# A third bank for a shared sum, rows turned ahead of its last quarter, shorter routing, results added on GpSimd, and a new order of the attention stage

## The diff under test

The shared sum of batch 2 gets bank 7, so the sums lie in banks 0, 6 and 7, and `second` no longer waits for the sum before to be added; instead the first two `down` wait for the sums in their banks. The first expert rows are turned (`turn_first`) after three quarters of batch 2's sum, as soon as batch 0's sum has been read. Routing: the logits' two parts are summed by one reduction, `q_last` is folded into new per-batch constants `base` and `thr`, and both choices are multiplied and reduced in one pair of operations; `next_blocks` has one operation more. At the end POOL adds both result rows of batches 0 and 2, DVE those of batch 1 and, after the shared sum, those of batch 3; the stores go in the order 1, 0, 2, 3, 4. In the last batch `logits`, `rank_rows`, `turn_out` and the shared matmuls stand in another order. The lists of all engines inside `batch` are reordered for every batch. The diff leaves out the other declarations and the reordering of DVE's, POOL's and ACT's lists inside `batch`, which has the same operations; the beginning of PE's is shown.

```diff
@@ -227,7 +229,7 @@
 
         Q_, M_, KS_, ST_, O_, T_ = 0, 1, 2, 4, 6, 7
 
-        AB_, SUM_ = 2, (0, 6)
+        AB_, SUM_ = 2, (0, 6, 7)
 
@@ -352,8 +354,10 @@
                 sp.wait_ge(returned[r], (RUN - r + RO - 1) // RO * 16)
             for i in range(B - 1, len(PIECES)):
                 load_results(i)
-            for i, (t, count) in enumerate(PIECES):
-                sp.wait_ge(out_done, i + 1)
+            for i, done, count in ((1, out_done, 1), (0, pool_added, 1), (2, pool_added, 2), (3, out_done, 2),
+                                   (4, out_done, 3)):
+                sp.wait_ge(done, count)
+                t, count = PIECES[i]
                 sp.dma_start(out[:, t:t + count, :], xs[:, t:t + count, :]).then_inc(stored, 16)
             sp.wait_ge(zeroed, 16)
             sp.wait_ge(stored, 16 * len(PIECES))
@@ -428,9 +432,8 @@
 
                 tiles = slice(QT * b, QT * b + QT)
                 dve.wait_ge(lgt_mm, b + 1)
-                parts = ps[:, M_, 0:2 * QT * NE].rearrange("p (t a e) -> p t a e", a=2, e=NE)
-                link(dve.tensor_copy(lg[:, tiles, :], parts[:, :, 0, :]))
-                dve.tensor_tensor(lg[:, tiles, :], parts[:, :, 1, :], lg[:, tiles, :], ALU.add).then_inc(lg_done, 1)
+                parts = ps[:, M_, 0:2 * QT * NE].rearrange("p (t a e) -> p t e a", a=2, e=NE)
+                dve.tensor_reduce(lg[:, tiles, :], parts, AX.X, ALU.add).then_inc(lg_done, 1)
 
             def pick(b, step):
 
@@ -448,12 +451,12 @@
                     link(dve.tensor_copy(choice[:, :, :], place[:, :, 0:2]))
                 elif step == 2:
                     ids = cst[:, C_TILE:C_TILE + NE].unsqueeze(1).to_broadcast([P, QT, NE])
-                    for k, one in enumerate((one1, one2)):
-                        last = dve.tensor_tensor(one[:, cols, :], choice[:, :, k:k + 1].to_broadcast([P, QT, NE]), ids,
+                    for k in range(2):
+                        last = dve.tensor_tensor(one[:, k, cols, :], choice[:, :, k:k + 1].to_broadcast([P, QT, NE]), ids,
                                                  ALU.is_equal)
                     link(last)
                 else:
-                    dve.tensor_tensor(sel[:, cols, :], one1[:, cols, :], one2[:, cols, :], ALU.add).then_inc(sel_done, 1)
+                    dve.tensor_tensor(sel[:, cols, :], one[:, 0, cols, :], one[:, 1, cols, :], ALU.add).then_inc(sel_done, 1)
                     dve.tensor_tensor(m2[:, cols].unsqueeze(2), top[:, :, 1:2], top[:, :, 0:1], ALU.subtract).then_inc(ex_in, 1)
 
             def gates(b):
@@ -470,11 +473,11 @@
 
                 tiles = slice(QT * b, QT * b + QT)
                 if step == 0:
-                    dve.wait_ge(routing_set, 6)
+                    dve.wait_ge(routing_set, 8)
                     dve.wait_ge(rank_mm, b + 1)
                     link(dve.tensor_tensor(cum[:, b + 1, :], ps[:, M_, QT * NE:QT * NE + NE], cum[:, b, :], ALU.add))
                     dve.tensor_tensor(rank[:, :, :], ps[:, M_, 0:QT * NE].rearrange("p (t e) -> p t e", e=NE),
-                                      per_row(cum[:, b, :]), ALU.add).then_inc(rank_read, 1)
+                                      per_row(base[:, b, :]), ALU.add).then_inc(rank_read, 1)
                 elif step == 1:
                     link(dve.tensor_scalar(full_up[:, :], cum[:, b + 1, :], 1.0, float(P - 1), ALU.max, ALU.add))
                     link(dve.tensor_scalar(full_up[:, :], full_up[:, :], 7, None, ALU.logical_shift_right))
@@ -489,22 +492,25 @@
                     link(dve.tensor_tensor(q_new[:, b, :], end[:, b, :], nb[:, b + 1, :], ALU.subtract))
                 elif step == 3:
                     link(dve.tensor_tensor(q_jump[:, b, :], q_new[:, b, :], q_last[:, b, :], ALU.subtract))
-                    link(dve.tensor_tensor(piece[:, :, :], piece[:, :, :], per_row(q_jump[:, b, :]), ALU.mult))
-                    link(dve.tensor_tensor(piece[:, :, :], piece[:, :, :], per_row(q_last[:, b, :]), ALU.add))
-                    link(dve.scalar_tensor_tensor(out=rank[:, :, :], in0=piece[:, :, :], scalar=float(P),
-                                                  in1=rank[:, :, :], op0=ALU.mult, op1=ALU.add))
+                    link(dve.scalar_tensor_tensor(out=piece[:, :, :], in0=piece[:, :, :], scalar=float(P),
+                                                  in1=per_row(q_jump[:, b, :]), op0=ALU.mult, op1=ALU.mult))
+                    link(dve.tensor_tensor(rank[:, :, :], piece[:, :, :], rank[:, :, :], ALU.add))
                 else:
-                    for k, one in enumerate((one1, one2)):
-                        link(dve.tensor_tensor(scr2[:, tiles, :], one[:, tiles, :], rank[:, :, :], ALU.mult))
-                        link(dve.tensor_reduce(slot_f[:, k, tiles], scr2[:, tiles, :], AX.X, ALU.add))
+                    link(dve.tensor_tensor(scr2[:, :, :, :], one[:, :, tiles, :],
+                                           rank[:, :, :].unsqueeze(1).to_broadcast([P, 2, QT, NE]), ALU.mult))
+                    link(dve.tensor_reduce(slot_f[:, :, tiles], scr2[:, :, :, :], AX.X, ALU.add))
                     dve.tensor_copy(slot[:, :, tiles], slot_f[:, :, tiles]).then_inc(slots_done, 1)
 
             def next_blocks(b):
 
-                dve.tensor_scalar(thr[:, b + 1, :], nb[:, b + 1, :], float(P), None, ALU.mult)
+                dve.tensor_scalar(kept[:, :], nb[:, b + 1, :], float(P), None, ALU.mult)
                 link(dve.scalar_tensor_tensor(out=q_step[:, :], in0=delta[:, b, :], scalar=0.0, in1=q_jump[:, b, :],
                                               op0=ALU.is_gt, op1=ALU.mult))
                 link(dve.tensor_tensor(q_last[:, b + 1, :], q_last[:, b, :], q_step[:, :], ALU.add))
+                for v, part in ((base, cum[:, b + 1, :]), (thr, kept[:, :])):
+                    last = dve.scalar_tensor_tensor(out=v[:, b + 1, :], in0=q_last[:, b + 1, :], scalar=float(P),
+                                                    in1=part, op0=ALU.mult, op1=ALU.add)
+                link(last)
 
             def tile_experts():
 
@@ -719,11 +723,11 @@
                     gates(b - 1)
                     slots(b - 1, 0)
                     slots(b - 1, 1)
-                    slots(b - 1, 2)
-                    slots(b - 1, 3)
                 if b == 0:
                     low_block(3)
                 if last:
+                    slots(b - 1, 2)
+                    slots(b - 1, 3)
                     slots(b - 1, 4)
                     next_blocks(b - 1)
 
@@ -759,7 +763,7 @@
             def add_shared(c):
                 dve.wait_ge(w2_mm, QT * c + QT)
                 rows = xs[:, QT * c:QT * c + QT, :]
-                dve.tensor_tensor(rows, ps[:, SUM_[c % 2], :].rearrange("p (q d) -> p q d", q=QT), rows,
+                dve.tensor_tensor(rows, ps[:, SUM_[c], :].rearrange("p (q d) -> p q d", q=QT), rows,
                                   ALU.add).then_inc(x2_done, 1)
 
             def publish_tiles():
@@ -777,7 +781,6 @@
             batch_norm(last, 0)
             linear_half(3)
             batch_low(last, 0)
-            linear_half(4)
             read_logits(last)
             pick(last, 0)
             pick(last, 1)
@@ -789,16 +792,17 @@
             slots(last, 2)
             slots(last, 3)
             slots(last, 4)
+            linear_half(4)
             linear_half(5)
             linear_half(6)
+            linear_half(7)
             tile_experts()
-            linear_half(7)
+            add_shared(0)
             linear_half(8)
             publish_tiles()
+            add_shared(1)
             linear_half(9)
-            add_shared(0)
             linear_half(10)
-            add_shared(1)
             linear_half(11)
             add_shared(2)
 
@@ -843,26 +847,29 @@
                     meta(n // 4 + 1)
 
 
-            def add_results(i):
+            def add_results(i, k):
 
                 t, count = PIECES[i]
                 dve.wait_ge(ld_r[i], 16)
                 rows = xs[:, t:t + count, :]
-                link(dve.tensor_tensor(rows, rows, xo[:, t:t + count, 0, :], ALU.add))
-                return dve.tensor_tensor(rows, rows, xo[:, t:t + count, 1, :], ALU.add)
-
-            for c in range(B - 1):
-                linear_half(EARLY + c)
-                add_results(c).then_inc(out_done, 1)
-            linear_half(EARLY + B - 1)
+                return dve.tensor_tensor(rows, rows, xo[:, t:t + count, k, :], ALU.add)
+
+            linear_half(EARLY)
+            linear_half(EARLY + 1)
+            add_results(1, 0).then_inc(first_added, 1)
+            linear_half(EARLY + 2)
+            dve.wait_ge(first_added, 1)
+            add_results(1, 1).then_inc(out_done, 1)
+            linear_half(EARLY + 3)
             for i in range(B - 1, len(PIECES)):
-                link(add_results(i))
                 t, count = PIECES[i]
                 q = t % QT
                 dve.wait_ge(w2_mm, QT * (B - 1) + q + count)
```

(214 more changed lines are left out.)

105 lines of the change are left out of this document (38 added, 67 removed).

## What the kernel has to compute

```python
x = x + attention(layernorm(x), ctx, ctx, Wq, bq, Wk, bk, Wv, bv, Wo, bo, mask)   # 16 heads, 154 keys
xf = layernorm(x)
logits = xf @ Wg                                     # 16 experts, top 2 by row
gates = softmax over the two chosen logits
y = sum over e of (silu(xf @ W1[e] + b1[e]) * (xf @ W11[e] + b11[e]) @ W2[e] + b2[e]) * gates[:, e]
z = silu(xf @ Ws1 + bs1) * (xf @ Ws11 + bs11) @ Ws2 + bs2      # the shared part, 512 hidden
return x + y + z
```

## Baseline

| what | value |
|---|---|
| median of 3 runs | 272.49 us (271.0 to 272.62) |
| time of the profiled execution | 272.06 us |
| its span in the profile | 270.3 us |
| PE busy | 250.0 us (92%) |
| DVE busy | 199.9 us (74%) |
| POOL busy | 157.0 us (58%) |
| ACT busy | 152.3 us (56%) |
| the chain that ended last, by engine | PE 72%, DVE 15%, ACT 4%, issue 4%, POOL 2%, DMA 2% |

### One profiled run, no edit

How to read it: one execution, slowest core, us unless ns; L and a number is a source line. 1 busy time by engine, 2 the same in 40 slices (tenths; PEclk the granted TensorE clock), 3 DMA queues, 4 the chain that set the end, 5 groups by cost and what they waited for, 6 DMA issues and landing times.

```text
span 270.3 us, 5756 instructions
## 1 busy us (share of the span) xinstructions
PE 250.0 (92%) x1661; PEld 194.1 (72%) x1661; DVE 199.9 (74%) x697; ACT 152.3 (56%) x356; POOL 157.0 (58%) x260
## 2 busy tenths in 40 slices
PE   7979899999999998999998679787999999999894
PEld 7856466576666666565655559677999999999884
DVE  2898768577777879889878766751677788777876
ACT  2636799787758777586767332321555545455340
POOL 3597854347971775888267770550366676666630
PEclk9999999999999999999999998999999999999999
DMA  6999991680009794010001110177559689594655
GB/s 185 384 356 395 396 409 63 65 90 2 0 0 143 253 393 154 21 55 8 1 9 52 51 39 10 32 245 208 160 146 297 206 262 306 155 287 162 172 178 197
DMA packets 28494, 44.24 MB, mean 164 GB/s; under 512 B 2752, under 2 KB 16064, under 8 KB 28464
## 3 DMA queue, kind: packets, MB, share of 16 engines
q1 hardware_dynamic: 21808, 36.57, 40.5%
q0 software_dynamic: 6656, 7.31, 12.6%
HBM read 27.05 MB, written 14.73 MB: 155 GB/s over the span
## 4 chain that ended last, share of the span: by engine, by line
PE 72%; DVE 15%; ACT 4%; issue 4%; POOL 2%; DMA 2%; DVEq 0%; ACTq 0%; POOLq 0%
PE ps L1719 8%; PE ps L1725 8%; PE ps L1736 8%; PE ps L1357 7%; PE ps L1383 6%; PE ps L1394 5%; PE ps L1398 4%; PE ps L1300 4%; PE ps L1634 4%; PE ps L1302 3%; PE ps L1301 3%; PE ps L1355 3%; PE ps L1381 2%; PE ps L1705 2%; DVE mpad L600 2%
## 5 line engine op out<-in xcount | busy, mean ns | idle before, releaser
L600 DVE TENSOR_REDUCE mpad<-ps 128x2 f32<-128x312 f32 x128 | 55.6, 475 | 18.4 <-PE ps L1357 18.2
L1058 POOL DMA_INDIRECT result_rows<-yo,dest x47 | 44.9, 955 | 34.3 <-DVE yo L833 33.7
L1125 ACT ACTIVATE pf<-ps 128x512 f32<-128x512 f32 x80 | 45.8, 594 | 17.1 <-PE ps L1383 9.8
L939 POOL DMA_INDIRECT slot_rows<-xr,slot x32 | 31.2, 975 | 20.3 <-DVE slot L500 11.2
L874 POOL TENSOR_SCALAR ks<-k_stack,cst 128x160 fp32r<-128x160 f32 x64 | 29.9, 479 | 21.5 <-DVE k_stack L572 21.4
L1357 PE MATMUL ps<-ks,qs 96*128 96x312 f32 x128 | 40.3, 380 | 1.1 <-DVE mpad L600 0.9
L1383 PE MATMUL ps<-qs,ks 128*128 128x512 f32 x64 | 31.7, 519 | 0.5 <-ACT pf L1125 0.5
L1285 ACT ACTIVATE e_s<-ps,wu 128x128 f32<-128x128 f32 x62 | 19.4, 363 | 21.8 <-PE ps L1719 21.8
L1357 PEld LDWEIGHTS ps<-ks,qs 96*128 96x128 f32 x128 | 24.1, 194 | 9.7 <-issue 5.4
L1736 PE MATMUL ps<-wd,e_h 128*128 (+1 forms) x188 | 28.6, 276 | 0.7 <-DVE yo L833 0.7
L1736 PEld LDWEIGHTS ps<-wd,e_h 128*128 128x128 f32 x188 | 24.7, 192 | 0.9 <-issue 0.9
(11 more groups left out here) (197 smaller groups left out, 581.2 us busy)
## 6 DMA issues: line engine op xcount, KB each, us to landing
wu<-w_biased SPq DMA_DIRECT2D x31, 322.0 KB, 3.7
wr<-w_up SPq DMA_DIRECT2D x1, 5152.0 KB, 25.4
w_biased<-wr SPq DMA_DIRECT2D x1, 5152.0 KB, 15.7
slot_rows<-zero SPq DMA_DIRECT2D x1, 3120.0 KB, 27.4
xg<-slot_rows SPq DMA_DIRECT2D x12, 260.0 KB
wd<-w_down SPq DMA_DIRECT2D x1, 2048.0 KB, 12.3
xo<-result_rows SPq DMA_DIRECT2D x3, 512.0 KB, 6.7
xs<-bor POOLq DMA_DIRECT2D x1, 1024.0 KB, 11.3
```

The costliest lines, as they stand in the source:

```text
L600: dve.tensor_reduce(mpad[:, m % 2, step // 2 * 2 + i, 2 * a:2 * a + 2], ps[:, KS_ + i, 0:2 * SKM].rearrange("p (c k) -> p c k", c=2), AX.X ...
L939: pool.indirect_dma_start(out=slot_dram[:, :], out_offset=bass.IndirectOffsetOnAxis(ap=slot[:, k, t:t + 1], axis=0), in_=xr[k][:, t, :], i ...
L1058: pool.indirect_dma_start(out=result_dram[:, :], out_offset=bass.IndirectOffsetOnAxis(ap=dest[:, n:n + 1], axis=0), in_=yo[:, n % RO, :], ...
L1125: act.activation(pf[:, n % RP, :], ps[:, ST_ + n % 2, :], ACT.Exp, scale=DK ** -0.5).then_inc(exp_done, 1)
```

## Forecast, written ahead of the run

PE and DVE were taken to set attention's pace in turns, PE to be busy through the experts; gains of 3.1 + 0.5 + 1 + 0.7 + 1 = 6.3 us gave about 266.2 us, predicted as 266.5, range 262.5 to 271.5.

## Measured

Faster: a run takes 0.58% less time than it did.

The changed kernel took 270.25 us (median of 20 runs, 268.39 to 273.31), the kernel before 272.04 us in the same rounds. The ratio is 0.9942 with a 95% interval of 0.992 to 0.9963: faster, by 0.6% (1.8 us), where 6 us were forecast. Two disturbed executions of the changed kernel are left out of the ratio. The profiled execution took 269.14 us with a span of 267.3 us; that of the kernel before had 272.06 and 270.3 us.

The account below looks back on a forecast made before the run.

Parts of the forecast that it names:

- The term for the end of the kernel: At the kernel's end, two adds and two waits leave DVE's last steps for POOL: only 0.7 us counted as gain.
- The sum for the part ahead of it: Gains before the kernel's end: 3.1 us for PE's waits, 0.5 routing, 1 last batch, 1 attention lists.
- The step that failed: At the end, POOL's four adds take 6.4 us and end just before DVE does; gain counted as 0.7 us.
- three waits of PE: Between attention and experts, PE's waits for a hidden half, batch 2's sum and the turned rows' copy vanish: 3.1 us.
- the shorter routing: Saves some 1 us of DVE's chain, mostly under PE's work, so 0.5 us counted.
- the last batch's earlier output turn and logits: In the last batch, turning the output and computing logits earlier gives about 1 us more.
- the new attention lists: Inside attention, the previous batch's projection, norm and logits come earlier and waits spread: 1 us over several batches, poorly known.
- the first three terms: Before the experts: 3.1 us for PE's three waits, 0.5 for routing, 1 for the last batch's output turn and logits.
- The strongest way to be slower: In attention, a reordered list stalls PE behind DVE or ACT, 2.5 us in each of four batches: 276 us; slower 0.09.

## Looking back

### Why the forecast of 266.5 us was wrong in size

The forecast was 266.5 us with a range of 262.5 to 271.5 us, and faster by over 1% at 0.74. The time, 270.25 us, lies in the range, but the gain is 0.6%, 1.8 us of the 6.0 us forecast. The direction was right. The term for the end of the kernel had the wrong sign, and that is the main cause. The sum for the part ahead of it came out right, but its terms did not.

**The main cause: the adds moved to POOL delay POOL's drain, which closes the program.** At the last expert matmul the changed kernel was 5.6 us ahead, at the end of the span 3.0 us. Its stores were in at 264.9 us, but the drain of POOL ended at 267.1 us, and no engine finishes before it. With the whole old end put back, DVE adding everything, the kernel took 267.37 us instead of 270.25, and was the fastest one measured. With the new end alone in the kernel before, it took 274.89 us instead of 272.15, a ratio of 1.0085 (1.0056 to 1.0113). The two agree: the new end costs 2.7 to 2.9 us by medians, 2.0 to 2.3 us by the ratios to the kernel before, and 2.2 to 2.6 us in the traces, from the last expert matmul to the end.

**What the drain follows.** In all seven traces it ended 6.7 us after POOL's last instruction: in the kernel before after a scatter that ended at 259.95 us (266.6), in the changed one after an add at 260.4 (267.1), with POOL adding one batch only at 257.8 (264.4), with no POOL adds at 254.0 (260.7). A memset of 0.10 us on POOL that waited for DVE's last add, put into the kernel with the old end, moved it to 271.2 us; that kernel took 272.59 us, 5.2 us more than without the memset, of which 4.7 us lie behind the last expert matmul. All seven kernels scatter rows by POOL; whether its drain is this long without that was not run. In the kernel before this drain was 3.2 us short of mattering (266.6 against 269.8 us). The Trainium skill ("VectorE: DVE Perf Modes", section "The DRAIN you can't avoid") speaks of drains of about 12 ns, constant on all five engines, that belong to a program's preamble and postamble. In this case's traces that fits SP's closing drain (13 ns). Those of DVE, ScalarE and PE are recorded from the start of the last work and end within about 0.1 us of its end; POOL's ends 6.7 us behind it. The measurement decides.

**The step that failed.** It was "they are 4 x 1.6 = 6.4 us and end just before DVE does, so I count only 0.7": a gain of 0.7 us from moving adds to POOL, which turned out as a loss of 2.6 us in the profiled pair (5.6 us ahead, then 3.0). The adds' own price was nearly right: they took 1.30, 1.63, 1.72 and 1.27 us, 5.9 us together, and ended 2.5 us before DVE. But an engine that ends before DVE was taken to be free of the end. The forecast looked at the chain of waits, which closes with DVE's adds and the store, and that chain shows no closing drain: in the changed profile it still ends in DVE's add at 262.5 us, 4.8 us before the span does. The 2.2 us between the stores' landing and the end of the changed kernel's span were the sign.

**Even without the drain the new end gains nothing.** From the last down matmul's start to the moment SP has all stores it took 12.9 us before (256.9 to 269.8) and 13.6 us after (251.3 to 264.9). With the new end alone in the kernel before it took 13.7 us; but with the old end in the changed kernel it took 13.4, so most of the 0.7 us there comes with the rest of the change, and what it is stays open. In the changed kernel's timeline the last first-half matmuls, the second half and DVE's closing adds stand so:

```profile
256.73 0.40 PE L1322 MATMUL ps<-x_hi,w 128*128 128x512 f32 x1
...
256.96 3.73 PE L1722 MATMUL ps<-w_raw,f_h 128*128 128x128 f32 x32
...
257.85 0.74 DVE L759 SCALAR_TENSOR_TENSOR f_h<-ps,vec,f_s 128x512 f32<-128x512 f32 x1
...
260.29 0.94 DVE L868 TENSOR_TENSOR xs<-xs,ps 128x256 f32<-128x256 f32 x2 [1.70 <-PE ps L1722]
```

DVE has its last hidden half ready earlier relative to the experts, but PE runs without a gap into its 32 second-half matmuls of 3.73 us, so DVE stands idle for 1.70 us. Then all six adds of batch 3 follow in a row, until 262.9 us; before, four of the six stood ahead of or between the parts of that sum. DVE's relief turned into a wait for PE, and work was put behind that wait. When one batch's adds were put into this idle time, and POOL kept only the other batch, the kernel took 268.62 us and no longer waited for POOL's drain.

**The sum ahead of the end was right, its terms were not.** The forecast gave 3.1 us for three waits of PE, 0.5 for the shorter routing, 1 for the last batch's earlier output turn and logits, and 1 for the new attention lists: 5.6 us. The traces show 5.6 us at the last expert matmul. That they agree is in part luck. With the old attention lists on all engines and everything else as changed the kernel was only 1.9 us ahead of the kernel before at the last expert matmul, where the first three terms promise 4.6; it took 272.59 us, 2.3 us more than the changed one. So the first three terms were too large and the lists, at 1.6 to 3.7 us, worth more than the 1 us counted.

Why the first terms were too large stands in the waits of PE. The three waits (1.53, 0.78 and 0.78 us) are gone, but the ranks, moved ahead of the shared sums, now wait 1.82 us for DVE's choice of experts, a wait that those sums had covered. Between the last exponent and the first down matmul PE is idle for 1.8 us less than before, not 3.1. That stretch became 3.8 us shorter (46.7 to 42.9), and another 1.7 us of it is a half-clock stretch that the profile of the kernel before had there and that of the changed one had not. The terms for the routing and for the earlier output turn were not tested apart.

**Clock.** The rest of the shortfall is that the profiled pair differ by 2.9 us (272.06 to 269.14), the medians by 1.8. The changed kernel's executions differ by their granted clock: the one at 0.997 took 268.39 us, the profiled one at 0.985 269.14, those at 0.98 from 270.38 to 271.2, those at 0.968 271.65 us and more. The kernel before kept a higher one: in the 32 executions of it beside the experiments the median of the mean granted clock was 0.99 (0.978 to 1.00), in the 20 of the changed kernel 0.98 (0.968 to 0.997). A part of that costs nothing: in the changed profile the clock of the last 2.2 us, in which only POOL's drain runs, is 0.69, and that alone lowers the mean by 0.003. Whether the change makes low stretches more frequent is not shown: with the old end put back and the same lists three executions of four had 0.99 to 1.00. That the stretch at 20 us is not caused by the lists themselves is seen there: the changed kernel had a clock of 0.79 from 20 to 36 us, which makes (1 - 0.79) x 2 x 16 = 6.7 us at 1.2 instead of 2.4 GHz, while the same lists with only the end put back had 1.00, and began the last exponent at 141.9 us instead of 143.0. In both, PE had waited 0.8 and 0.7 us for the row maxima and their copies just before. So 1.1 us of the changed profile is such a stretch.

The strongest way to be slower that the forecast named, a reordered list that stalls PE in every batch, did not come: PE is busier in the third batch's stretch, 32.9 of 33 us instead of 31.7.

### What to carry to other kernels

Look at the closing instructions of every engine as well as the chain of busy work: the program ends when the last engine has drained, and here POOL's drain came 6.7 us after its last instruction, so POOL needs to be done that much ahead of the last store's landing. Work given to POOL near the end is hidden only up to that point: all four adds made the kernel 2 to 3 us slower than none, two of them held nothing up, and neither made it faster than leaving all adds to DVE. And before an engine is relieved near the end, see which engine its last steps will wait for then: adds put ahead of that wait are free, adds behind it are not. The same holds for an instruction moved forward to remove a wait: see what it waits for itself in its new place, as the ranks did here for 1.82 us. And when the sum of a forecast comes out right, take its terms apart in a run before trusting them.

### What the runs showed of the hardware

POOL's closing drain ended 6.7 us after its last instruction in all seven kernels, whether that was a scatter of 0.96 us, an add of 1.27 us or a memset of 0.10 us that came after 8.5 us of idleness. DVE's drain (0.46 us) was recorded from the start of its last add and ended within 0.1 us of that add's end, ScalarE's (0.72 us) likewise with its last activation; SP's took 0.013 us.

DVE's adds of two SBUF tiles, 128x512, took 1.11 us beside POOL's adds in the changed kernel and 0.68 us with the old end, where POOL was not adding; DVE's hidden halves, which read PSUM and one SBUF tile, took 0.74 us beside them and 0.75 us before. POOL's own adds took 1.27 to 1.72 us. The Trainium skill ("SBUF — State Buffer", section "Who interferes with whom") states that a DVE instruction with two SBUF inputs contends with a GpSimd instruction that reads SBUF; the trace agrees. It calls the shared ports an exclusive lock, where the order of issue decides who blocks. The trace fits that too. DVE's two adds in the changed kernel were

```profile
255.11 1.11 DVE L855 TENSOR_TENSOR xs<-xs,xo 128x512 f32<-128x512 f32 x1
...
256.81 1.11 DVE L855 TENSOR_TENSOR xs<-xs,xo 128x512 f32<-128x512 f32 x1
```

and both ended 0.55 us after the POOL add that was running when they began (those ended at 255.67 and 257.37 us); with one batch only on POOL it was 0.56 and 0.54 us. POOL's adds that began while such a DVE add ran took 1.63 and 1.72 us, the others 1.30 and 1.27.

A stretch at 1.2 GHz cost more in one stage than in another. The changed kernel was profiled with a clock of 0.79 from 20 to 36 us, and a kernel with the same lists there with 1.00: 6.7 us at half clock, or 3.4 us of full-speed matmul time, made the last exponent 1.1 us later, so most of it was hidden, in a stage where PE also waits for DVE and ACT. With the old end, the kernel with the memset had 0.92 from 145 to 187 us, also 6.7 us at half clock, where the one without it had 1.00: both began the last exponent at 141.9 us, and the first began its last down matmul 2.0 us later.
